# Attention inside a token-mixer, attention and mixture-of-experts tower: a new interleaving of three batches on every engine

**Profiler page.** One profiled execution on the slowest core, in us unless ns is written; L12 is line 12 of the kernel. 1 busy time (PEld: TensorE's weight loads), 2 busy tenths in 40 slices (PEclk: granted clock), 3 DMA queues, 4 the chain that ended last, 5 costly groups with the idle time before them and its releaser, 6 DMA issues. The chain is left out here.

```text
span 1320.0 us, 19534 instructions
## 1 busy us (share of the span) xinstructions
PE 1040.9 (79%) x4768; PEld 571.7 (43%) x4786; DVE 620.8 (47%) x1625; ACT 296.9 (22%) x579; POOL 363.2 (28%) x534
## 2 busy tenths in 40 slices
PE   0445338787788778785989849999999999999995
PEld 0345336456356355443334424444444444444442
DVE  8999825445445445337298623322322323223221
ACT  2111112232232231322310312222222222222221
POOL 0000032011020120101000924545554555455553
PEclk9866767898898898886999979999999999999998
DMA  3032321020120220202005134866777687766584
GB/s 145 16 81 65 80 64 31 21 50 7 45 50 2 49 50 2 50 2 73 1 1 196 59 119 105 231 161 156 176 195 225 144 266 193 222 145 183 138 231 123
DMA packets 59393, 137.07 MB, mean 104 GB/s; under 512 B 23328, under 2 KB 24992, under 8 KB 54576
## 3 DMA queue, kind: packets, MB, share of 16 engines
q1 hardware_dynamic: 40048, 89.35, 20.6%
q0 software_dynamic: 19296, 47.10, 18.4%
HBM read 176.21 MB, written 35.70 MB: 161 GB/s over the span
## 5 line engine op out<-in xcount | busy, mean ns | idle before, releaser
L1539 PE MATMUL ex_gu<-ex_wt,ex_xT 128*128 x680 | 324.5, 600 | 16.4 <-DVE ex_uc L1618 8.4
L1539 PEld LDWEIGHTS ex_gu<-ex_wt,ex_xT 128*128 128x128 f32 x680 | 121.7, 192 | 147.2 <-issue 147.2
L1666 POOL DMA_INDIRECT out_dram<-ex_ys,ex_sidx x84 | 133.9, 1594 | 179.7 <-ACT ex_ys L1598 132.5
L1606 DVE COPY ex_xT<-ex_tx 128x512 f32<-128x512 f32 x86 | 59.5, 692 | 252.1 <-PE ex_tx L1530 252.1
L1576 PE MATMUL ex_y<-ex_wt,ex_actT 128*128 x336 | 158.1, 593 | 0.0
L766 DVE CUSTOM_DVE_ANT_0 at_masked<-at_S,at_mask 128x129 f32<-128x129 f32 (+1 forms) x256 | 81.7, 357 | 108.8 <-PE at_S L517 107.3
L1598 ACT ACTIVATE ex_ys<-ex_y,ex_share 128x512 f32<-128x512 f32 x84 | 57.7, 687 | 294.3 <-PE ex_y L1576 287.3
L517 PE MATMUL at_S<-at_KS,at_QS 96*128 96x258 f32 x256 | 73.3, 360 | 52.9 <-DVE at_nmax L766 27.9
L1633 POOL DMA_INDIRECT ex_xg<-x_rows,ex_gidx x90 | 90.6, 1006 | 73.8 <-POOL ex_gidx L1630 71.7
L847 POOL TENSOR_TENSOR at_rstd<-at_ve,at_power 128x2 f32<-128x2 f32 x8 | 5.6, 705 | 342.6 <-DVE at_ve L741 342.6
L320 PE MATMUL ssm_ps<-ssm_v,ssm_q 64*64 64x64 f32 x1024 | 47.3, 276 | 65.7 <-DVEq L283 65.7
(11 more groups left out here) (292 smaller groups left out, 1640.0 us busy)
## 6 DMA issues: line engine op xcount, KB each, us to landing
ex_wt<-in_wexp_dram SPq DMA_DIRECT2D x89, 1536.0 KB
at_QS<-at_qh SPq DMA_DIRECT2D x64, 128.0 KB, 2.4
x_rows<-rt_xa SPq DMA_DIRECT2D x16, 272.0 KB
ssm_rows<-ssm_c SPq DMA_DIRECT2D x8, 512.0 KB, 3.8
H<-ssm_rows SPq DMA_DIRECT2D x16, 256.0 KB, 3.9
at_QS<-at_ql SPq DMA_DIRECT2D x32, 128.0 KB, 2.4
out_dram<-H SPq DMA_DIRECT2D x16, 256.0 KB
at_watt<-in_watt_dram SPq DMA_DIRECT2D x1, 1536.0 KB, 8.7
```

Source lines behind the costliest of these rows:

```text
L1539: last = M(gu[n % 2][:], xT[n % 2][:, kc, :], wt[:, bass.ds(base + kc * 2 * FF, 2 * FF)], start=(kc == 0), stop=(kc == KC - 1))
L1606: V.tensor_copy(xT[n % 2][:].rearrange("p k t -> p (k t)"), tx[:]).then_inc(tx_taken, 1)
L1666: P.indirect_dma_start(T["acc"], bass.IndirectOffsetOnAxis(ap=sidx[n][:], axis=0), ys[n][:], None, compute_op=ALU.add).then_inc(scattered[ ...
```

**Starting point.**

| | kernel before |
|---|---|
| median of three runs | 1321.53 us |
| profiled execution, its own time | 1321.82 us |
| span of that execution | 1320.0 us |
| TensorE busy (matmul / weight load) | 1040.9 us (79%) / 571.7 us (43%) |
| VectorE, ScalarE, GpSimd busy | 620.8, 296.9, 363.2 us |
| attention: its first row transpose, its last context product | start at 174.6 us, end at about 595 us of the span |

**Task.**

```python
h = _L0_tok_ref(x, ...)                       # (8, 256, 512)
h = concatenate([broadcast(cls_tok), h], axis=1)      # (8, 257, 512)
h = h + attn(_layernorm(h), c_attn_w, c_attn_b, c_proj_w, c_proj_b)
h = h + ffn(_layernorm(h), ...)               # 32 experts, 4 of them per token, and a shared one

def attn(hidden, c_attn_w, c_attn_b, c_proj_w, c_proj_b):   # 16 heads of 32, one k and one v for all
    qkv = hidden @ c_attn_w.T + c_attn_b
    q = qkv[..., :D].reshape(B, S, H, hd); k = qkv[..., D:D + hd]; v = qkv[..., D + hd:]
    scores = einsum('bqhd,bkd->bhqk', q, k) * hd ** -0.5, causal
    ctx = einsum('bhqk,bkd->bqhd', softmax(scores), v).reshape(B, S, D)
    return ctx @ c_proj_w.T + c_proj_b
```

**Change tried.** All engine orders of the attention are written anew. TensorE's loop now works on three batches: the end of `b - 1`, the first scores of `b`, and the projections of `b + 1` (with the row transposes of `b + 2`). The 16 pairs of first scores of a batch, which stood in part next to each other, are each put between two pieces of other work. A projection slice is issued whole instead of in halves. The loop has one iteration more, so tile 1 of a batch is finished in the iteration behind. Normalising moves from VectorE (subtract, multiply) to ScalarE (scale and bias, with a small product on VectorE for the bias); the low part of the context moves from VectorE to GpSimd; the chain that inverts the softmax sums is cut into steps with maxima between them instead of waits. `bank_order` follows the new order. GpSimd splits queries ahead of keys. The amount of arithmetic stays as it was but for the small bias product.

```diff
+        nmr = sb("nmr", [128, 2])
...
+        turned, inverted = sem("turned"), sem("inverted")
...
-                for b in range(-1, NCH):
-                    if b >= 0:
+                for b in range(-1, NCH + 1):
+                    if b >= 1:
+                        place_maxima(b - 1, 1)
+                    if 0 <= b < NCH:
                         place_maxima(b, 0)
-                        place_maxima(b, 1)
                     if b + 1 < NCH:
                         stack_queries(b + 1)
...
-                def project_in(b, m, half):
-
-                    if half == 0:
-                        if m == 0:
-                            for p in range(2):
-                                bank, use = bank_of("x", b, p)
-                                pe.wait_ge(g_free[bank], use)
-                        take_bank("q", b, m)
-                    bank, _ = bank_of("q", b, m)
-                    for kc in (2 * half, 2 * half + 1):
+                def project_in(b, m):
+                    if m == 0:
+                        for p in range(2):
+                            bank, use = bank_of("x", b, p)
+                            pe.wait_ge(g_free[bank], use)
+                    tile, full = take_bank("q", b, m)
+                    for kc in range(KC):
                         for w_, x_ in ((wh, xh), (wh, xl), (wl, xh)):
-                            last = M(G[bank][:, 0:256], w_[:, kc, 128 * m:128 * m + 128], x_[:, kc, :],
+                            last = M(tile[:, 0:256], w_[:, kc, 128 * m:128 * m + 128], x_[:, kc, :],
                                      start=(kc == 0 and w_ is wh and x_ is xh), stop=(kc == KC - 1 and w_ is wl))
-                    if half == 1:
-                        last.then_inc(g_full[bank], 1)
+                    last.then_inc(full, 1)
...
+                for b in range(-2, NCH + 1):
+                    now, old, new, next_rows = 0 <= b < NCH, b >= 1, 0 <= b + 1 < NCH, b + 2 < NCH
+                    if old:
+                        transpose_maxima(b - 1, 1)
+                    if new:
+                        project_in(b + 1, 0)
+                    if now:
+                        scores(b, 0, 0)
+                    if new:
+                        project_in(b + 1, 1)
+                    if now:
+                        scores(b, 0, 1)
+                    if new:
+                        project_in(b + 1, 2)
+                    if now:
+                        scores(b, 0, 2)
+                    if new:
+                        project_in(b + 1, 3)
+                    if now:
+                        scores(b, 0, 3)
+                    if old:
+                        cls_scores(b - 1, 1)
+                    if now:
+                        scores(b, 0, 4)
+                    if old:
+                        key_scores(b - 1, 1, 0, (0, 1))
+                    if now:
+                        scores(b, 0, 5)
+                    if old:
+                        key_scores(b - 1, 1, 0, (2, 3))
+                    if now:
+                        scores(b, 0, 6)
+                    if old:
+                        key_scores(b - 1, 1, 1, (0, 1))
+                    if now:
+                        scores(b, 0, 7)
+                    if old:
+                        context(b - 1, 1, 0)
+                    if now:
+                        scores(b, 1, 0)
+                    if old:
+                        key_scores(b - 1, 1, 1, (2, 3))
+                    if now:
                         transpose_maxima(b, 0)
+                        scores(b, 1, 1)
+                    if old:
+                        context(b - 1, 1, 1)
+                    if now:
+                        scores(b, 1, 2)
+                    if old:
+                        project_out(b - 1, 0, (0, 1))
+                        project_out(b - 1, 0, (2, 3))
+                    if now:
+                        scores(b, 1, 3)
+                    if new:
+                        project_in(b + 1, 4)
+                        project_in(b + 1, 5)
+                    if now:
+                        scores(b, 1, 4)
                         cls_scores(b, 0)
+                    if new:
+                        transpose_values(b + 1)
+                    if now:
+                        scores(b, 1, 5)
+                    if next_rows:
+                        transpose_rows(b + 2, 0)
+                    if now:
+                        key_scores(b, 0, 0, (0, 1))
+                        scores(b, 1, 6)
+                    if old:
+                        project_out(b - 1, 1, (0, 1))
+                    if next_rows:
+                        transpose_rows(b + 2, 1)
+                    if now:
+                        key_scores(b, 0, 0, (2, 3))
+                        scores(b, 1, 7)
+                    if old:
+                        project_out(b - 1, 1, (2, 3))
+                    if now:
                         context(b, 0, 0)
...
-                def probs(b, p, kc):
+                def probs(b, p, kc, js):
                     if b > 0:
                         act.wait_ge(pv_done, 2 * b + p - 1)
-                    for j in range(4):
+                    for j in js:
                         k = exp_index(b, p, kc, j)
                         act.wait_ge(x_full, k + 1)
                         A.activation(pt[:, p + kc, j, :], X[k % 2][:], ACT.Exp).then_inc(exp_done, 1)
 
+                def normalize(b, p):
+                    act.wait_ge(nmr_ready, b + 1)
+                    if b > 0:
+                        bank, use = bank_of("x", b - 1, p)
+                        act.wait_ge(g_full[bank], use)
+                    A.activation(xn[:, p, :], H[:, 2 * b + p, :], ACT.Identity, bias=nmr[:, p:p + 1],
+                                 scale=rstd[:, p:p + 1]).then_inc(xn_ready, 1)
+
                 A.copy(identb[:], ident[:]).then_inc(consts_ready, 1)
                 A.copy(maskb[:], maskt[:].unsqueeze(1).to_broadcast([128, 4, 128])).then_inc(consts_ready, 1)
-                for b in range(-1, NCH):
-                    nb = b + 1
-                    if nb < NCH:
-                        round_rows(nb, 0)
...
+                for b in range(-2, NCH + 1):
+                    now, old, new, next_rows = 0 <= b < NCH, b >= 1, 0 <= b + 1 < NCH, b + 2 < NCH
+                    if old:
+                        round_maxima(b - 1, 1)
+                    if new:
+                        take_projection(b + 1, 0)
+                        take_projection(b + 1, 1)
+                        take_projection(b + 1, 2)
+                    if old:
+                        probs(b - 1, 1, 0, (0, 1))
+                        probs(b - 1, 1, 0, (2, 3))
+                        probs(b - 1, 1, 1, (0, 1))
+                        round_context(b - 1, 0)
+                    if new:
+                        take_projection(b + 1, 3)
+                    if old:
+                        probs(b - 1, 1, 1, (2, 3))
+                    if now:
+                        round_maxima(b, 0)
+                    if old:
+                        cls_probs(b - 1, 1)
+                    if new:
+                        round_queries(b + 1)
+                        take_projection(b + 1, 4)
+                    if next_rows:
+                        normalize(b + 2, 0)
+                    if new:
+                        take_projection(b + 1, 5)
+                    if old:
                         round_context(b - 1, 1)
+                    if now:
                         cls_probs(b, 0)
+                    if next_rows:
+                        normalize(b + 2, 1)
+                    if new:
+                        take_values(b + 1)
+                    if next_rows:
+                        round_rows(b + 2, 0)
+                    if now:
+                        probs(b, 0, 0, (0, 1))
+                    if next_rows:
+                        round_rows(b + 2, 1)
+                    if now:
+                        probs(b, 0, 0, (2, 3))
...
-                def normalize(b):
+                def mean_share(b):
                     dve.wait_ge(rstd_ready, b + 1)
-                    for p in range(2):
-                        if b > 0:
-                            bank, use = bank_of("x", b - 1, p)
-                            dve.wait_ge(g_full[bank], use)
-                        V.tensor_scalar(xn[:, p, :], H[:, 2 * b + p, :], mv[:, p, 0:1], rstd[:, p:p + 1],
-                                        ALU.subtract, ALU.mult).then_inc(xn_ready, 1)
+                    if b > 0:
+                        dve.wait_ge(xn_ready, 2 * b)
+                    V.scalar_tensor_tensor(out=nmr[:], in0=mv[:, :, 0], scalar=-1.0, in1=rstd[:],
+                                           op0=ALU.mult, op1=ALU.mult).then_inc(nmr_ready, 1)
...
-                    done(V.transpose(rec, den))
-                    done(V.reciprocal(inv[:], rec.rearrange("q (k c) -> q k c", c=32)[:, :, 0]))
```

(227 more changed lines are left out.)

1 line of the change is left out of this document (removed).

**Estimate beforehand.** The prediction took TensorE, with its removable waits, to set the attention's pace: 9 us less for each of seven repeated batches, 63 us, against some 6 us for a longer end, about 57 us less, gave 1264 us, range 1238 to 1292 us.

**After the run.** Faster: a run takes 8.6% less time than it did.

The changed kernel takes 1208.28 us (median), and its ratio to the kernel before is 0.914 (95% interval 0.910 to 0.918). One of the four executions behind that median ran in a slower state of the chip (1293.34 us at a granted clock of 0.80), and all ratios here are of fast executions, which took 1203.75 to 1208.95 us. The profiled execution has a span of 1205.8 us for 1320.0 us, 114.2 us less.

What follows compares the result with a forecast made beforehand.

Steps and rivals of the forecast that it cites:

- TensorE's waits bound the stage: Attention: TensorE sets the pace, with 10 to 11 us of waits per 52 us batch, of a kind an order can remove.
- 42 to 44 us: Attention's repeated batches: forecast period, where it was 52 us, with most of TensorE's waits gone.
- a part of the clock back: TensorE in the attention: granted clock of 0.87 expected to recover partly, helping the period to 42 to 44 us.
- 9 us for each of seven batches: Attention's seven repeated batches: forecast gain from the shorter period, 63 us in all.
- The floor of 36 us: TensorE per attention batch: the same matmuls at full clock, estimated as 0.87 x 41.5 = about 36 us.
- The new waits of "2 to 3 us": Attention batch: about 2 to 3 us of new waits from the tighter chain between VectorE, ScalarE and GpSimd.
- VectorE's relief: VectorE per attention batch: loses the normalising, 2 x 0.985 us, and the low context, which GpSimd takes.
- some 23 us: VectorE's work still left in a period of 42 us, so VectorE isn't the limit.
- The longer end: Attention's end: tile 1 of the last batch finishes alone, its maxima's DRAM trip uncovered, costing some 6 us.
- The way to the other side: Late sum inversion on VectorE holds ScalarE, then TensorE: 9 us a batch, about 1330 us with the end; slower: 0.06.

**Why the prediction had the direction right and the size wrong.**

The prediction gave 1264 us with a range from 1238 to 1292 us; the kernel takes 1208.28 us, 114 us less than before in the profiled executions, where about 57 were forecast. The main cause of the gain is that TensorE hardly waits within a batch any more and therefore works at full clock and without breaks: a batch takes 33.9 us instead of 52, with a granted clock of 1.00 instead of 0.87 and 0.8 us between busy stretches instead of 10 to 11.

- **That TensorE's waits bound the stage, and that an order can remove them** was right. With the old order and only the two moves to ScalarE and GpSimd the kernel took 1331.17 us, 0.7% more than before; with the new order and both operations left on VectorE it took 1210.98 us. Waits for maxima, for stacked queries and for the low context, about 7 us a batch, became 0.6 us or nothing.
- **The step that failed is the period: "42 to 44 us", "a part of the clock back", hence 9 us for each of seven batches.** With the waits gone, 41.5 us of busy time and 2 to 3 us of new waits, 42 to 44 us leave at most some 2 us for shorter busy time. The period is 33.9 us, so 18 us went from a full batch, and 120 us over the seven repetitions (the first and the last are shorter), where 63 were forecast. About 10 of the 18 us are time without a busy TensorE, not far from the 8 that the forecast's own numbers give (10 to 11 less 2 to 3). The other 8.3 us are the term that was mis-sized: 41.3 to 41.7 us of busy time became 33.1 for the same matmuls.
- **The clock came back whole, as it had been lost through the waits.** Filling the waits of the old order with matmuls that nobody reads raised the clock from 0.87 to 1.00 and made the kernel faster, 1295.54 us for 1320.68, although nothing was ready sooner. The batch's own matmuls then took about 36 us of busy time (44.8 us less 8.7 us of the filling, an estimate), so some 5 of the 8.3 us are the clock's. In reverse, putting eight pairs of scores a batch next to each other in the changed kernel brought waits of 0.5 us on average (15.9 us in 34, the longest 1.4), and with them a clock of 0.92 and a period of 44.4 us. The trace of the old kernel shows both levels in matmuls of 512 columns that follow each other: behind a wait of 2.2 us they start 0.23 us apart, at 2.4 GHz (405.16 and 405.39 us); behind two more waits, of 0.65 and 1.7 us, they start 0.43 us apart, at 1.2 GHz (412.44 and 412.86). The Trainium skill's page "TensorE: Matmul & The Clock Gate", section "HAM oscillation — how this bites in real kernels", tells of a loop in which each wait for data pulls the clock down again. These traces agree that waits bring it down, but not that each one does: of the three waits just named, the first and longest left the clock full.
- **The floor of 36 us**, busy time multiplied by the mean clock, was right for the old order: that is what its matmuls take at full clock in the kernel with filled waits. Even so it was not used: with 2 to 3 us of new waits it would have given 38 to 39 us. It is too high for the new order, by 3 us, since a sequence broken up by waits has busy time that a closed one has not: a matmul of 512 columns shows 0.39 us at full clock, but the next one starts 0.23 us behind it. The bunched pairs agree: 38.9 us of busy time at a clock of 0.92 are again about 36. Leaving out 24 matmuls a batch (2.7 us) in the changed kernel shortened the period by 2.6 us, so 33.1 us is TensorE's work in this order, and it is the limit now.
- **The new waits of "2 to 3 us"** from a tighter chain did not come: all that is left comes to 1.2 us a batch. The chain is delicate, though. Inverting the sums in one piece on VectorE costs 3.0 us a batch (1224.14 us), and splitting keys ahead of queries on GpSimd 1.3 us by its trace (1213.66 us).
- **VectorE's relief** was right in kind and small: the two moves together are worth 1.7 us a batch within the new order. They pay although the low context takes 1.28 us on GpSimd for 0.69 us on VectorE: without them TensorE waits 6.0 us for maxima between 240 and 430 us, with them not at all. VectorE was forecast at "some 23 us" a batch; the forecast's own numbers (23 to 25 us, less 2.0 and 1.4) give 20 to 22, and 21.3 were measured. The Trainium skill's page "GPSIMD Engine Reference", section "4.1 Engine selection", gives about twice VectorE's time for such operations with two inputs; here it is 1.9 times.
- **The longer end** was sized rightly, 6 us forecast and 6.0 us measured from batch 7's maxima on, in part by luck. The uncovered trip of the last maxima through DRAM, which was the forecast's reason, shows as a wait of 3.9 us; the last wait for the low context, now on GpSimd, grew from 2.3 to 4.5 us, which the forecast didn't name.
- **The way to the other side**, a late inversion on VectorE that holds ScalarE and through it TensorE at 9 us a batch, did not show: TensorE's longest wait for ScalarE in the steady batches is 0.6 us. The inversion in one piece does cost 3.0 us a batch, but by another path: pairs of scores wait for the maxima that stand behind it on VectorE (9.8 us in 9 waits from 240 to 400 us).

How much of the 18 us the looser coupling of three batches would bring by itself stays open: with bunched pairs 7.6 us remain, but the one-piece inversion and the moves overlap with that, and no run took the coupling alone away. Nor was it settled whether the 4 us less in the stages behind are more than scatter.

**What to carry to other kernels.**

Where the engine that sets the pace idles in short pieces and its granted clock is below 1.00, count the clock as a second gain beside the waits: estimate the period from the same instructions' spacing where they run closed at full clock, not from busy time multiplied by a mean clock, which still holds what the breaks add (36 us here for 33.1). Two buffers in a ping-pong with another engine hide that engine only if other work of about its time stands between each two uses, so spread such pairs evenly over work of neighbouring iterations, and cut the other engine's long pieces so that none exceeds that spacing. Moving operations to idle engines pays after the order is right, and hardly before.

**What the runs showed that was not expected.**

Useless matmuls made a kernel faster: 73 a batch, some 8.7 us of them by their spacing of 0.12 us, shortened the period by 4 to 5 us. Waits of 0.5 us on average, some eight a batch, were enough to take the mean clock to 0.92. And GpSimd, busy 10 of 34 us, cost TensorE 1.3 us a batch by the order of two of its operations alone.
